# A mixture-of-experts up product with the weights as stationary operand, so that its result comes out already turned

**Profiler page.** How to read it: one execution, slowest core, us unless ns; L and a number is a source line. 1 busy time by engine, 2 the same in 40 slices (tenths; PEclk the granted TensorE clock), 3 DMA queues, 4 the chain that set the end, 5 groups by cost and what they waited for, 6 DMA issues and landing times.

```text
span 627.6 us, 13954 instructions
## 1 busy us (share of the span) xinstructions
PE 554.0 (88%) x4512; PEld 389.2 (62%) x4513; DVE 389.4 (62%) x1227; ACT 326.4 (52%) x979; POOL 276.7 (44%) x265
## 2 busy tenths in 40 slices
PE   6688998888696498999999789999999999987997
PEld 4566666666464356667766546666666666655775
DVE  0457677765457934544543766687787787747753
ACT  2556666652140533333322267877778787847430
POOL 4255565633000559942605968658656606002000
PEclk9789899997977789999999799999999999998999
DMA  8550000000480142223211000001010000000002
GB/s 223 155 219 20 13 23 21 22 22 22 176 327 0 42 152 76 84 76 73 53 43 59 3 24 27 14 26 37 2 37 27 11 11 0 13 12 12 1 23 65
DMA packets 20528, 35.21 MB, mean 56 GB/s; under 512 B 4166, under 2 KB 14904, under 8 KB 19630
## 3 DMA queue, kind: packets, MB, share of 16 engines
q1 hardware_dynamic: 14764, 19.40, 9.6%
q0 software_dynamic: 2880, 6.82, 4.3%
q10 hardware_dynamic: 2836, 8.37, 3.8%
HBM read 25.41 MB, written 6.36 MB: 51 GB/s over the span
## 4 chain that ended last, share of the span: by engine, by line
PE 62%; DVE 18%; issue 6%; ACT 4%; DMA 2%; POOL 1%; DVEq 1%; ACTq 0%; SPq 0%; POOLq 0%
PE pair L772 7%; PE pair L661 5%; PE pair L932 4%; PE pair L492 4%; PE bank L678 4%; PE bank L781 3%; DVE eup L1689 2%; PE pair L606 2%; PE bank L517 2%; PE pair L831 2%; ACT eup L1237 2%; PE bank L616 2%; DVE eup L1591 2%; PE pair L810 2%; PE bank L899 2%
## 5 line engine op out<-in xcount | busy, mean ns | idle before, releaser
L1237 ACT ACTIVATE eup<-eup,mn 82x164 f32<-82x164 f32 x256 | 107.7, 422 | 46.5 <-DVE mn L1689 46.0
L1689 DVE CUSTOM_DVE_ANT_0 eup<-pair,qb 82x164 f32<-82x164 f32 x256 | 70.5, 320 | 32.0 <-PE pair L772 30.8
L772 PE MATMUL pair<-edn,eup 128*82 128x492 f32 (+1 forms) x192 | 87.5, 538 | 0.8 <-DVE h L1586 0.8
L781 PEld LDWEIGHTS bank<-ident,eup 82*82 82x82 f32 x512 | 43.8, 119 | 52.6 <-issue 35.1
L781 PE MATMUL bank<-ident,eup 82*82 82x82 f32 x512 | 52.4, 234 | 4.3 <-ACT eup L1237 2.9
L2013 POOL TENSOR_TENSOR edn<-eup,hmask 128x1312 f32<-128x1312 f32 x14 | 33.0, 2375 | 47.2 <-ACT eup L1219 47.2
L1237 ACT ACTIVATION_READ_ACCUMULATOR eup<-eup,mn 82x1 f32 x256 | 48.1, 188 | 0.0
L661 PE MATMUL pair<-eup,tiles 128*128 x252 | 46.5, 331 | 0.6 <-issue 0.6
L492 PE MATMUL pair<-qb,eup 64*82 64x164 f32 x384 | 42.2, 333 | 4.0 <-ACT eup L1050 3.4
L1918 POOL DMA_INDIRECT tiles<-rows_in,owner x14 | 15.0, 1072 | 69.1 <-DVE slot L1577 55.1
L1883 POOL TENSOR_TENSOR eup<-eup 128x82 f32<-128x82 f32 (+3 forms) x32 | 18.1, 593 | 58.8 <-DVE eup L1376 58.8
(11 more groups left out here) (277 smaller groups left out, 1292.8 us busy)
## 6 DMA issues: line engine op xcount, KB each, us to landing
eup<-in_eup ACTq DMA_DIRECT2D x4, 1536.0 KB, 11.7
routed_out<-tiles SPq DMA_DIRECT2D x28, 128.0 KB, 1.7
x2T<-x2Ts SPq DMA_DIRECT2D x15, 164.0 KB, 2.3
eup<-in_w SPq DMA_DIRECT2D x2, 1024.0 KB, 5.7
eup<-in_edn SPq DMA_DIRECT2D x2, 768.0 KB, 9.9
tiles<-in_edn SPq DMA_DIRECT2D x2, 768.0 KB, 14.0
rows_in<-x2s SPq DMA_DIRECT2D x8, 160.0 KB
out<-h SPq DMA_DIRECT2D x8, 160.0 KB
```

Source lines behind the costliest of these rows:

```text
L772: mm(bank[4 + u % 2][0:TT, 0:w * T], q1[p][:, half, t * TT:(t + 1) * TT], kb[p][:, half, n:n + w, :], start=True, stop=True).then_inc(s_sp ...
L781: last = nc.tensor.transpose(bank[6 + u % 2][0:TT, (kt * w + i) * TT:(kt * w + i + 1) * TT], ring[u % 4][0:TT, i, kt * TT:(kt + 1) * TT], ...
L1237: ins = acte(ring[u % 4][0:TT, i, :], ring[u % 4][0:TT, i, :], ACT.Exp, scale=-1.0, bias=mn[:, col:col + 1], accum_out=rsum[p][:, col:col ...
L1689: ins = v.tensor_tensor_reduce(out=ring[u % 4][0:TT, i, :], in0=bank[4 + u % 2][0:TT, i * T:(i + 1) * T], in1=fade[t][:, half * HH + n + i ...
```

**Timings so far.**

| what | value |
| --- | --- |
| time, median of 3 runs | 630.77 us |
| the profiled execution's own time, and its span | 629.81 us, 627.6 us |
| PE busy over the span | 554.0 us (88%) |
| weight loads (PEld) busy | 389.2 us (62%) |
| DVE, ACT busy | 389.4 us (62%), 326.4 us (52%) |
| the routed stage in the span | about 240 to 327 us |
| mean granted TensorE clock | 0.955 of full speed |

**Computes.**

```python
for e in range(E):
    g = xf @ wg[e].T            # 256 -> 384
    u = xf @ wu[e].T            # 256 -> 384
    y = silu(g) * u @ w_down[e].T   # 384 -> 256
    out = out + comb[:, e:e + 1] * y
```

**Modification.** In `up` the operands are exchanged: a 128x128 block of the expert's weights is stationary, and the 128 rows are the moving operand. For each half (gate and up) there are now 3 blocks of the hidden width x 2 blocks of depth x 3 products = 18 matmuls of 128 columns, where there were 6 of 384. The result lies with the hidden width on partitions, so `turn_hidden` goes. `hidden` writes its product back in place into PSUM bank 2 + 2p; the high and the low part are taken from there instead of bank 5. `up(j)` now waits until the low part of tile j - 2 has been taken.

```diff
             def up(j, p, e):
                 pe.wait_ge(s_xgTp, j + 1)
-                since(pe, s_rh, j - 1)
+                since(pe, s_rhTp, j - 1)
                 for half in range(2):
-                    for c in range(KC):
-                        for i, (kw, kx) in enumerate(PRODUCTS):
-                            last = mm(bank[1 + 2 * p + half][:, 0:HALF], xgTp[p][:, kx, c, :],
-                                      eupc[:, c, bass.ds(e * (2 * UN) + (kw * UN + half * HALF), HALF)],
-                                      start=(c == 0 and i == 0), stop=(c == KC - 1 and i == 2))
+                    for k in range(FC):
+                        for c in range(KC):
+                            for i, (kw, kx) in enumerate(PRODUCTS):
+                                last = mm(bank[1 + 2 * p + half][:, k * P:(k + 1) * P],
+                                          eupc[:, c, bass.ds(e * (2 * UN) + (kw * UN + half * HALF + k * P), P)],
+                                          xgTp[p][:, kx, c, :],
+                                          start=(c == 0 and i == 0), stop=(c == KC - 1 and i == 2))
                 last.then_inc(s_rups, 1)
-
-            def turn_hidden(j, p):
-                pe.wait_ge(s_rh, j + 1)
-                since(pe, s_rhTp, j)
-                for k in range(FC):
-                    last = nc.tensor.transpose(bank[5][:, k * P:(k + 1) * P], rh[p][:, k * P:(k + 1) * P], ident[:, :])
-                last.then_inc(s_rhTps, 1)
 
             def tile_step(j, k, e, before=None, more=True):
...
                 after = expert(j + 1) if more else None
-                turn_hidden(j - 1, 1 - p)
                 down(j - 2, p, before)
...
-            def hidden_turned(j, p):
-                act.wait_ge(s_rhTps, j + 1)
+            def hidden_high(j, p):
+                act.wait_ge(s_rh, j + 1)
                 since(act, s_rdps, j - 1)
-                nc.scalar.copy(rhTp[p][:, 0, :, :].rearrange("p k n -> p (k n)"), bank[5][:, 0:FC * P]).then_inc(s_rhT, 1)
+                nc.scalar.copy(rhTp[p][:, 0, :, :].rearrange("p k n -> p (k n)"), bank[2 + 2 * p][:, 0:HALF]).then_inc(s_rhT, 1)
...
             def hidden(j, p):
                 dve.wait_ge(s_rg, j + 1)
-                since(dve, s_rhTps, j - 1)
-                v.tensor_tensor(rh[p][:, :], rg[:, :], bank[2 + 2 * p][:, 0:HALF], ALU.mult).then_inc(s_rh, 1)
-
-            def hidden_turned(j, p):
+                v.tensor_tensor(bank[2 + 2 * p][:, 0:HALF], rg[:, :], bank[2 + 2 * p][:, 0:HALF], ALU.mult).then_inc(s_rh, 1)
+
+            def hidden_low(j, p):
 
                 dve.wait_ge(s_rhT, j + 1)
-                v.tensor_tensor(rhTp[p][:, 1, :, :].rearrange("p k n -> p (k n)"), bank[5][:, 0:FC * P],
+                v.tensor_tensor(rhTp[p][:, 1, :, :].rearrange("p k n -> p (k n)"), bank[2 + 2 * p][:, 0:HALF],
                                 rhTp[p][:, 0, :, :].rearrange("p k n -> p (k n)"), ALU.subtract).then_inc(s_rhTp, 1)
```

More of the change, by code:

```diff
@@ L198, in early_fusion_kernel @@
         ry = [tiles[:, (2 + i) * D:(3 + i) * D] for i in range(2)]
-        rg, *rh = [tiles[:, 6 * D + i * HALF:6 * D + (i + 1) * HALF] for i in range(3)]
+        rg = tiles[:, 6 * D:6 * D + HALF]
         EN, UN, DN = 2 * 2 * HALF, 2 * HALF, D
@@ L297, in early_fusion_kernel @@
         s_xgTps, s_xgT, s_rups, s_rg, s_rh = sem("xgT_ps"), sem("xgT_sb"), sem("routed_up_ps"), sem("routed_gate_sb"), sem("routed_hidden")
-        s_rhTps, s_rhT, s_rdps, s_ry, s_yst = sem("rhT_ps"), sem("rhT_sb"), sem("routed_down_ps"), sem("routed_y_sb"), [sem(f"routed_stored{i}") for i in range(2)]
+        s_rhT, s_rdps, s_ry, s_yst = sem("rhT_high"), sem("routed_down_ps"), sem("routed_y_sb"), [sem(f"routed_stored{i}") for i in range(2)]
         s_yg = [sem(f"gathered{i}") for i in range(2)]
@@ L702, in _ @@
             up(1, 1, expert(1))
-            turn_hidden(0, 0)
             tile_step(2, 2, expert(2), more=False)
@@ L709, in _ @@
             up(RT - 1, 1, expert(RT - 1))
-            turn_hidden(RT - 2, 0)
             down(RT - 3, 1, expert(RT - 3))
-            turn_hidden(RT - 1, 1)
             down(RT - 2, 0, expert(RT - 2))
             down(RT - 1, 1, expert(RT - 1))
-            pe.wait_ge(s_rh, RT)
             pe.wait_ge(s_rhTp, RT)
@@ L1179, in _ @@
             silu(1, 1)
-            hidden_turned(0, 0)
+            hidden_high(0, 0)
             x_high(3, 1)
             silu(2, 0)
-            hidden_turned(1, 1)
+            hidden_high(1, 1)
             with act.Fori(0, RT // 4 - 1) as i:
@@ L1187, in _ @@
                     silu(4 * i + 3 + n, (3 + n) % 2)
-                    hidden_turned(4 * i + 2 + n, n % 2)
+                    hidden_high(4 * i + 2 + n, n % 2)
             silu(RT - 1, 1)
-            hidden_turned(RT - 2, 0)
-            hidden_turned(RT - 1, 1)
+            hidden_high(RT - 2, 0)
+            hidden_high(RT - 1, 1)
             shared_gate(2)
@@ L1626, in _ @@
             hidden(1, 1)
-            hidden_turned(0, 0)
+            hidden_low(0, 0)
             def tile_step(j, p):
@@ L1631, in tile_step @@
                 hidden(j, p)
-                hidden_turned(j - 1, 1 - p)
+                hidden_low(j - 1, 1 - p)
                 lowered(j - 2, p)
@@ L1640, in _ @@
             hidden(RT - 1, 1)
-            hidden_turned(RT - 2, 0)
+            hidden_low(RT - 2, 0)
             lowered(RT - 3, 1)
-            hidden_turned(RT - 1, 1)
+            hidden_low(RT - 1, 1)
             lowered(RT - 2, 0)
```

**Effect.** The edit cost 8.0% of the run time.

The changed kernel took 677.34 us (median of 4 runs, 676.41 to 679.68), against 631.27 us (median of 4) of the kernel before in the same session: the ratio is 1.080, with a 95% interval of 1.074 to 1.085. The profiled execution took 676.41 us, its span is 674.2 us. The side was forecast; the size, 46 us and not 9, was not. Some runs of a kernel come out over 1.5% slower than its fastest: the medians here are of all runs, the ratios and their intervals of the others alone.

What follows compares the result with a forecast made beforehand. The new wait of `up` for the low part was to bind: a step of 2.17 + 1.74 = 3.91 us, or 4.15, against 3.65; 27 steps cost 7 to 13.5 us, less about 1 in the tail: 639.5 us, range 631 to 651.

Steps and rivals of the forecast that it cites:

- The side: Whole kernel: slower by over 1%, chance 0.63; within 1% 0.29; faster by over 1% 0.08.
- a new wait: `up(j + 1)` waits for tile j - 1's low part: 1.74 us from `up`'s end to the next first matmul.
- TensorE sets the pace: Kernel before, where the change acts: TensorE busy 48.5 of 50 us, 3.65 us a tile; nothing else waits long.
- 36 matmuls of 128 columns cost 56 to 63 ns each: In `up`: each matmul brings its own weight load, most with an address to compute; 2.0 to 2.25 us a tile.
- the sum: One step: 2.17 us of `up` + 1.74 of wait = 3.91 us, or 4.15 at 63 ns, against 3.65.
- About 1 us is saved in the tail: At the kernel's end, where the transposes go: less about 1 us.
- The other side, 620 us: Whole kernel: wait met in time, all the transposes' time kept, 0.4 x 28 = 11 us; faster by over 1%, 0.08.

**Why the prediction named the right side and the wrong size.**

The main cause of the 46 us: `up` now computes 24 weight addresses a tile from the expert's number where it computed 8, and TensorE's sequencer, which carries out such register instructions by itself and in order, needs 124 ns for each. 16 x 0.124 = 1.98 us a tile, of which 1.79 come through: 0.12 us of waits went with the transposes, and the small rest fits the little slack that the sequencer had. 27 steps of +1.79 us are 48 us, and what lies around them is 1.7 us shorter. Shown four times: with one address instead of 24 the kernel took 637.8 us, with fixed ones 637.2, with twelve 646.1, and the kernel before, with only its long matmuls cut in three so that it too computes 24, took 674.0 (the unchanged kernel before took 626.5 to 631.3 us, the median of its runs beside each).

That the side came out right was luck. The prediction named a new wait as the reason, and in the changed kernel that wait costs nothing that can be measured.

- *TensorE sets the pace, since it is busy 48.5 of 50 us and nothing else waits long.* Half true, and the start of the error. In steps with one reading of the expert's number into a register TensorE was busy throughout, at 3.48 us a step. In those with two its sequencer was busy for 3.97 us and TensorE waited for it: the idle time put down to "issue", 2.1 us in 7 times from 240 to 320 us. Over four steps in a row, 14.65 us, the sequencer made one pause of 0.19 us. A busy share of 97% hid that the queue behind it was just as full. It has no busy time of its own on the page; it had to be counted.
- *36 matmuls of 128 columns cost 56 to 63 ns each, 2.0 to 2.25 us a tile, with an address to compute for most.* **This step failed; `up` took about 3.1 us a tile.** (36 x 63 ns is 2.27 us, not 2.25, which weighs nothing.) The lower end is right for the array: with fixed addresses `up` lasts 2.18 us, one matmul 0.22, so they come (2.18 - 0.22) / 35 = 56 ns apart. But the address was treated as a little extra on each matmul. It is an instruction of 124 ns, and 24 of them for 36 matmuls make 83 ns a matmul and 3.0 us a tile. Both matmuls and addresses can be done at the same time, so the longer of the two counts, not the array's time and a bit.
- *The readings of the expert's number have no term in the sum.* They had been hidden behind the long `up`: the sequencer finished 8 addresses in 1.0 us and read the numbers while 12 long matmuls ran for 2.1. Now it is done with `up` only when TensorE is, so the readings lie bare, as 1.48 and 0.77 us of idle time ahead of `down`.
- *The new wait for the low part binds, 1.74 us from `up`'s end to the next start, step 3.9 to 4.15 us.* Not in the changed kernel: when ScalarE and VectorE took the high and low part ahead of `silu` and `hidden`, so that the wait no longer runs through the `up` just done, it still took 674.4 us. The loop itself was read nearly rightly: with fixed addresses it is 1.63 us, and that step 3.81. But it set only two of every four steps of that kernel; in the others two readings of the expert's number held TensorE back, for which the sum has no term. The mean of 3.99 us lies in the forecast range of the step in part by chance. That kernel took 637.2 us, 1.6% more than the kernel before; 1.4% was forecast. Taking the parts first then took it to 623.1 us, of which the steps account for 6.6 us. So the forecast of 639.5 us describes, more or less, a kernel whose addresses are free.
- *About 1 us is saved in the tail.* Behind the start of the last `up` 1.4 us are, and 0.2 us ahead of the first.
- *The other side, 620 us, if the wait is met and the transposes' time kept.* This is 1.7% under the kernel before. With fixed addresses and the parts taken first the kernel took 623.1 us, 0.7% (0.2 to 1.3%) under it. The wait is out of the way there, but TensorE still stands idle ahead of `down` for "issue", 6.3 us in 10 times from 240 to 320 us, where the readings fall.

The Trainium skill, "TensorE: Matmul & The Clock Gate", section "Back-to-back issue gap", gives about 81 ns for each of a stream of matmuls of 128 columns with their weight loads, and 56 ns (N / 2.4 + 2.5) for an isolated gap. In the changed kernel matmuls come 81 ns apart and their loads 84 ns, which looks like the first figure. But with one address computed a tile the same loads and matmuls come at 56 ns, so here the 81 to 84 come from the addresses, and the measurement decides: the stream of loads and matmuls runs at what the page gives for the isolated gap.

The Trainium skill, "Advanced Engine Details and Errata", section "Sequencer Loop", says that engine instructions go into a queue, while a control instruction is carried out by the sequencer's own code. The trace agrees with both: the matmuls of `up` start between the address computations, which the sequencer carries out itself, and the addresses are 124 ns apart (median) whether one matmul starts between two of them or two. So in `up` handing over a matmul took it no time that can be seen; computing an address did.

**What to carry to other kernels.**

Where TensorE's operands are addressed through registers, count the addresses computed in a step, times the 124 ns measured here, add 0.75 us for each value read from memory into a register, and set the sum beside the engine's busy time. Cutting each long matmul in three tripled the addresses here, though the array streams the same columns. Idle time put down to "issue" on an otherwise full engine is a reason to add up its sequencer's instructions; here it was the sign that the sequencer was near its limit. When exchanging stationary and moving operand, ask which arrangement needs fewer addresses for the operand whose address varies; no run here tried a form with fewer addresses that still reads each expert's own weights.

**What the runs showed of the hardware.**

- Address computations on TensorE's queue start 124 ns apart (median, all 672), though a record shows 46 ns, in the kernel before as in the changed one; going by the records, 24 of them would take 1.1 us and not 3.0.
- One reading of the expert's number takes the sequencer about 0.75 us, of which the load's record shows 0.30.
- Weight loads of 128x128 float16 are hidden almost fully behind matmuls of only 128 columns at a granted clock of 1.00 (250 to 300 us): 56 ns a pair, with fixed addresses and with one register address, where the columns alone need 54.
- `hidden` writing in place into PSUM took 562 ns on the mean, against 554 for writing to SBUF: the new place of its result costs 8 ns.
